# Causal attention stage: other places for the experts' pieces in batch one, and another order of copies, inverses and exponentials

### What does this kernel compute?

```python
def _L1_ffn_ref(x, ...):                       # runs twice: layers six and eight
    hid = _swiglu(fx @ w1_shared)
    for e in range(8):                         # top 2 of 8 weights are not zero
        routed_out = routed_out + wdense[:, e:e + 1] * (hid @ w2[e])
    return shared_out + routed_out

def _L1_attn_b_ref(x, w_qkv, w_out):           # 16 heads of 64, 256 tokens
    att = jnp.einsum('bhqd,bhkd->bhqk', q, k) * scale
    att = jnp.where(causal, att, -jnp.inf)
    att = jax.nn.softmax(att, axis=-1)
    y = jnp.einsum('bhqk,bhkd->bhqd', att, v)
    return jnp.einsum('bte,de->btd', y, w_out)
...
x = x + _L1_ffn_ref(_layernorm(x), ...)
x = x + _L1_attn_b_ref(_layernorm(x), ...)
x = x + _L1_ffn_ref(_layernorm(x), ...)
```

### Which lines change?

In batch one (`n == 0`) the eight steps of the experts' pieces go to other places: the first to the end of the start of the stage, the others to places 0, 2, 3, 5, 6, 8 and 9 instead of 1, 3, 4, 6, 7, 9 and 10. With that, odd pieces (ScalarE) stand at `side(3v)` and even ones (VectorE) at `side(3v+2)`; before, even ones stood at `side(3v)` and odd ones at `side(3v+1)`. In every visit of every batch, ScalarE copies the transposed probabilities of the second head before the second pair of exponentials; VectorE takes all four maxima before it inverts the last head of the next visit, and copies the first head before it inverts the first head of the visit after. Two waits of TensorE stand earlier to match.

```diff
@@ act_batch
             if far < B:
                 exps(far, VISIT * fv)
+            if near < B:
+                act_copy_pt(near, VISIT * nv + 1)
+            if far < B:
                 exps(far, VISIT * fv + 1)
             side(3 * v + 1)
-            if near < B:
-                act_copy_pt(near, VISIT * nv + 1)
@@ dve_batch
             if far < B:
                 maxima(far, VISIT * fv)
+            for s in range(1, VISIT) if far < B else ():
+                maxima(far, VISIT * fv + s)
             if near < B:
                 invert(near, VISIT * nv + 3)
-            for s in range(1, VISIT) if far < B else ():
-                maxima(far, VISIT * fv + s)
             side(3 * v)
             for i in odd[:1] if 0 < n < last else ():
                 dve_piece(n + 1, i)
-            if far < B:
-                invert(far, VISIT * fv)
             if near < B:
                 dve_copy_pt(near, VISIT * nv)
             if far < B:
+                invert(far, VISIT * fv)
                 invert(far, VISIT * fv + 1)
@@ build
-        g_in_d_start = dict(zip((0, 1, 3, 5, 7), steps((2, 3), range(5), (4, 5))))
-        g_in_d_first = dict(zip((0, 1, 3, 4, 6, 7, 9, 10), steps((2,), range(5, 9), (7,)) + steps((3,), range(5, 9), (7,))))
+        g_third_pair = steps((2,), range(5, 9), (7,)) + steps((3,), range(5, 9), (7,))
+        g_in_d_start = dict(zip((0, 1, 3, 5, 7, NPIECE - 1), steps((2, 3), range(5), (4, 5)) + g_third_pair[:1]))
+        g_in_d_first = dict(zip((0, 2, 3, 5, 6, 8, 9), g_third_pair[1:]))
@@ VectorE's program
             def in_d_first(s):
                 g_steps(g["dve_step"], g_in_d_first)(s)
-                if s == 7:
+                if s == 6:
                     g["measure"](2)
@@ TensorE's program
             def in_d_start(s):
-                g_steps(g["pe_step"], g_in_d_start)(s)
                 if s == NPIECE - 1:
                     g["wait_released"](3, 4)
+                    pe.wait_ge(d["act_pieces"], 6 * 2)
+                g_steps(g["pe_step"], g_in_d_start)(s)
             def in_d_first(s):
-                if s == 0:
-                    pe.wait_ge(d["act_pieces"], 6 * 2)
                 g_steps(g["pe_step"], g_in_d_first)(s)
-                if s == max(g_in_d_first):
+                if s == 10:
                     g["wait_piece"](3, 3)
```

### What did one profiled run look like?

One profiled execution on the slowest core, in us unless ns is written; L12 is line 12 of the kernel. 1 busy time (PEld: TensorE's weight loads), 2 busy tenths in 40 slices (PEclk: granted clock), 3 DMA queues, 4 the chain that ended last, 5 costly groups with the idle time before them and its releaser, 6 DMA issues.

```text
span 607.4 us, 12153 instructions; the slowest of 8 cores (603.4 to 607.4 us)
## 1 busy us (share of the span) xinstructions
PE 506.1 (83%) x4072; PEld 373.7 (62%) x4072; DVE 375.6 (62%) x1285; ACT 311.3 (51%) x892; POOL 249.8 (41%) x476
## 2 busy tenths in 40 slices
PE   0278999769878859999999997899787999998884
PEld 0155667555555647878878785467454868785562
DVE  7579999648765463645545458357655466656566
ACT  1068999822122217465556554336455666766423
POOL 7464330157542362725083001613255363545334
PEclk9999999897898869999999999899987999998978
DMA  7554030011000040802030000000000000000000
GB/s 193 112 168 87 14 46 1 2 49 48 1 2 3 1 52 15 177 25 40 1 54 2 1 2 1 1 0 2 1 2 2 0 2 2 2 2 1 1 18 17
DMA packets 22380, 17.44 MB, mean 29 GB/s; under 512 B 3488, under 2 KB 20912, under 8 KB 21808
## 3 DMA queue, kind: packets, MB, share of 16 engines
q1 hardware_dynamic: 22320, 16.68, 13.0%
HBM read 9.86 MB, written 0.52 MB: 17 GB/s over the span
## 4 chain that ended last, share of the span: by engine, by line
PE 61%; DVE 17%; ACT 8%; issue 6%; POOL 5%; SPq 1%; DMA 1%; ACTq 0%; POOLq 0%; DVEq 0%
PE banks L1526 8%; PE banks L1544 4%; PE banks L2245 4%; PE banks L2275 3%; PE banks L1534 3%; PE banks L2228 3%; PE banks L1762 3%; PE banks L520 3%; PE banks L2287 2%; PE banks L1561 2%; PE banks L2254 2%; PE banks L685 2%; PE banks L2231 2%; PE banks L533 2%; PE banks L1045 2%
## 5 line engine op out<-in xcount | busy, mean ns | idle before, releaser
L2008 POOL TENSOR_SCALAR r_pt<-r_pt,c_share 128x128 f32<-128x128 f32 (+1 forms) x128 | 52.8, 425 | 87.3 <-DVE c_share L2130 87.0
L1312 ACT ACTIVATE r_prob<-banks,r_nmax 128x256 f32<-128x256 f32 x128 | 51.6, 485 | 54.1 <-DVE r_nmax L1417 54.1
L1417 DVE TENSOR_REDUCE r_nmax<-banks 128x2 f32<-128x512 f32 x64 | 41.2, 685 | 47.3 <-PE banks L1534 44.1
L317 ACT ACTIVATE a_prob<-a_sc,a_nmax 128x256 f32<-128x256 f32 x128 | 55.8, 504 | 19.2 <-DVE a_nmax L403 19.2
L1526 PE MATMUL banks<-r_kt,r_spread 128*128 128x256 f32 x256 | 61.4, 383 | 0.0
L113 POOL TENSOR_SCALAR root<-moments 128x2 f32<-128x2 f32 x32 | 6.1, 191 | 130.1 <-DVE moments L146 119.5
L2042 ACT ACTIVATE r_pt<-r_pt,c_nmax 128x128 f32<-128x128 f32 (+1 forms) x128 | 56.6, 449 | 0.0
L403 DVE CUSTOM_DVE_ANT_0 a_sc<-banks,a_bias 128x256 f32<-128x256 f32 x128 | 48.1, 418 | 7.7 <-PE banks L510 7.3
L2121 DVE CUSTOM_DVE_ANT_0 r_pt<-banks,c_mask 128x128 f32<-128x128 f32 (+1 forms) x128 | 37.9, 352 | 21.3 <-PE banks L2245 20.4
L1526 PEld LDWEIGHTS banks<-r_kt,r_spread 128*128 128x128 f32 x256 | 46.9, 193 | 5.5
L520 PE MATMUL banks<-ident,a_prob 128*128 128x128 f32 x256 | 39.8, 280 | 7.6 <-ACT a_prob L317 3.1
(11 more groups left out here) (271 smaller groups left out, 1198.3 us busy)
## 6 DMA issues: line engine op xcount, KB each, us to landing
a_bias<-in_a_bias SPq DMA_DIRECT2D x4, 1024.0 KB, 8.2
a_stack<-a_parts SPq DMA_DIRECT2D x48, 64.0 KB
r_stack<-r_parts SPq DMA_DIRECT2D x48, 64.0 KB
x_stream<-in_x SPq DMA_DIRECT2D x4, 128.0 KB, 2.6
g_w<-in_g_w SPq DMA_DIRECT2D x1, 512.0 KB, 4.4
c_wq<-in_c_wq SPq DMA_DIRECT2D x1, 512.0 KB, 7.0
c_wk<-in_c_wk SPq DMA_DIRECT2D x1, 512.0 KB, 7.8
c_wv<-in_c_wv SPq DMA_DIRECT2D x1, 512.0 KB, 8.0
```

Of the source, the lines that this page charges most:

```text
L317: ins = act.activation(prob[:, at, qt, :], sc[:, at, qt, :], ACT.Exp, bias=nmax[:, at, qt:qt + 1], scale=-1.0)
L1312: ins = act.activation(prob[:, s % 4, i, :], ps_s[:, s % 4, i * SEQ:(i + 1) * SEQ], ACT.Exp, bias=nmax[:, s % 4, i:i + 1], scale=-1.0)
L1417: dve.tensor_reduce(nmax[:, s % 4, :], ps_s[:, s % 4].rearrange("p (i k) -> p i k", i=2), AX.X, ALU.min).then_inc(m_done, 1)
L2008: ins = pool.tensor_scalar(prob[:, at, span], prob[:, at, span], 0.0, share[:, at, t:t + 1], ALU.add, ALU.mult)
```

### What were the times without the change?

| | before |
|---|---|
| median of 3 runs | 610.86 us (610.3 to 621.52) |
| the profiled execution | 609.27 us, span 607.4 us |
| cores' spans | 603.4 to 607.4 us |
| granted TensorE clock, mean of a core | 0.934 to 0.948 |
| TensorE busy | 506.1 us (83%) |
| VectorE busy | 375.6 us (62%) |
| ScalarE busy | 311.3 us (51%) |
| GpSimd busy | 249.8 us (41%) |
| share of the chain that ended last: TensorE, VectorE, ScalarE, issue, GpSimd | 61%, 17%, 8%, 6%, 5% |

### What was expected?

The prediction took a chain through the experts' pieces, with no engine full, to bound the causal stage's first batch. Its terms, 1.5 - 4.8 - 0.6 = -3.9 us, gave 607.0 us, range 603.5 to 610.2 us.

### Faster or slower?

Run time went down by 1.5%.

The changed kernel takes 601.34 us (600.36 to 603.26, 4 runs). Its ratio to the kernel before is 0.9846, with a 95% interval of 0.9825 to 0.9866; of 610.86 us that is 9.4 us less, 8.2 to 10.7 us. The profiled execution took 600.45 us, with a span of 598.5 us; cores' spans are 594.6 to 598.5 us and their mean TensorE clock 0.945 to 0.959. In some executions the cores of one die show a lower granted clock and take some per cent longer: ratios and medians are of executions without that, and the one trace of such an execution, that of the last piece put back, is read on core 0 of the other die.

What follows compares the result with a forecast made beforehand.

Steps and rivals of the forecast that it cites:

- What bounds the batch: First batch of the causal stage: no engine is full; a chain through VectorE's add and ScalarE's scaling of experts' pieces bounds it.
- 1.2 us in each of four visits: First batch of the causal stage: expected gain per visit from shorter TensorE stands, -4.8 us in all.
- half of 2.5 us of standing: First batch: TensorE's two stands per visit, 1.09 + 1.43 = 2.5 us, should shrink by half but not vanish.
- The visit keeps both pieces: First batch: each visit still holds an even and an odd piece, one reason the 2.5 us of stands would not vanish.
- the forecast of 4.8: First batch: total gain expected from its four visits at 1.2 us each, -4.8 us.
- Ahead of the batch: Start of the stage: the first piece, 1.51 us of adds before the first copies, moves there and costs +1.5 us.
- The new order can win nothing: From batch two on: pieces are the attention's own and TensorE is always busy, so no gain there.
- busy in 16.0 of 16.0 us: From batch two on: TensorE's busy time as read from the profile, the ground for expecting no gain.
- The last batch: Chain passes through 1.06 us of exponentials ahead of the copy; the earlier copy gives 0.3 us in two visits, -0.6 us.
- the forecast's way to the other side: Later inverses feed GpSimd later; TensorE waits for probabilities in each of 14 visits, 0.4 us each; time about 612.5 us.

### Why was the prediction wrong?

I had forecast 607.0 us, 3.9 us less, with a range of 603.5 to 610.2 us; measured were 601.34 us and a ratio of 0.9846. The direction was right, the size less than half of the true one. **The main cause of the outcome** is that batch one of the causal stage went from 44.7 to 34.1 us: TensorE stands less for copies and adds that are tied to the experts' pieces, one piece has left the batch, and the granted clock stays at 1.00 in it. The edit that does most alone is ScalarE's copy of the second head ahead of the second exponentials: with it alone in the old kernel the ratio was 0.9899 (6.2 us), against 0.9846 for the whole.

- **What bounds the batch: right.** The forecast named a chain through VectorE's add, the piece's matmul, ScalarE's scaling and its copy to the last transposes. With the copy alone moved ahead of scaling, plain visits fell from 9.1 us (at full clock) to 8.0 us (the first to 7.5), although TensorE still stood 1.09 us for the add.
- **"1.2 us in each of four visits", half of 2.5 us of standing: this step failed.** For the three plain visits it was about right at full clock: TensorE stood 2.5 us in one before (1.1 and 1.4 us) and 1.4 us after (0.4 and 1.0 us), and a visit went from 9.1 to 8.0 us. It failed in two terms. The smaller is the fourth visit, which the forecast took to be like the others. It took 15.4 us before on the slowest core and 14.2 on one whose clock fell only there, and is 10.0 us now. At full clock, by the estimate below, it gained 2.8 us and not 1.2: TensorE stood 1.09 us for the add and 1.28 us for the scaled piece ahead of the output projection, and stands 0.63 us now; the other 1.1 us is mostly the matmul of a piece that is no longer there. "The visit keeps both pieces" is not so for this visit. With only the orders changed it took 13.3 us at full clock; with the last piece alone put back behind the exponentials it took 11.5 us.
- **The clock was left out, though the view by stretch showed it, and is the larger term.** In the old kernel it was 0.94, 0.82 and 0.83 in visits two to four of core 1. The same program took 9.1 us per plain visit on core 3 at 1.00, and 9.5 and 10.6 us on core 1: 1.8 us in the plain visits together. In the fourth visit core 3's projection took 5.23 us, against 3.84 us at full clock, and core 1's whole visit was 1.2 us longer than core 3's: 1.4 + 1.2 = 2.6 us. So about 4.4 of core 1's 10.6 us are clock, an estimate from these rows. The other 6.2 us (3.4 in the plain visits, 2.8 in the fourth) stand against the forecast of 4.8.
- **Ahead of the batch: the size right, in part by luck.** The forecast put 1.5 us for the first piece's adds alone, and the start of the stage grew by 1.7 us. The add made TensorE's stand for VectorE's copy grow by only 0.9 us, from 0.68 to 1.57 us; the rest is the piece's own matmul, 0.9 us from its start to that of the next one, which the sum had left out.
- **"The new order can win nothing" in batches two and three: true, but it costs.** They grew by 0.8 us each, 1.6 us that the sum lacked. The cause is ScalarE's order: with it put back they were 33.8 and 33.0 us as before. The rows behind "busy in 16.0 of 16.0 us" were of batch three only; in batch two TensorE had a stand of 0.81 us for GpSimd's probabilities (L2008).

A visit of batch three before; its scores start at 518.02 us:

```profile
516.61 0.49 ACT L2050 ACTIVATE r_pt<-banks 128x384 f32<-128x384 f32 x1
...
518.35 0.49 ACT L2050 ACTIVATE r_pt<-banks 128x384 f32<-128x384 f32 x1
...
519.53 1.52 PE L2275 MATMUL banks<-r_pt,c_v 128*64 128x256 f32 x16
```

And after; its scores start at 509.51 us:

```profile
508.10 0.49 ACT L2050 ACTIVATE r_pt<-banks 128x384 f32<-128x384 f32 x1 [1.01 <-PE banks L2254]
...
509.49 0.17 DVE L2131 RECIPROCAL c_share<-c_total 128x2 f32<-128x2 f32 x1 [1.09 <-ACT r_pt L2042]
...
510.16 0.55 DVE L2137 COPY r_pt<-banks 128x384 f32<-128x384 f32 x1
...
510.72 0.48 ACT L2050 ACTIVATE r_pt<-banks 128x384 f32<-128x384 f32 x1
...
511.29 1.52 PE L2275 MATMUL banks<-r_pt,c_v 128*64 128x256 f32 x16 [0.20 <-issue]
```

ScalarE now comes to the earlier copy 1.01 us before the transposes are there and stands, with the exponentials behind it. All that follows on ScalarE is 0.9 us late: its last copy before the values (L2275) ends 1.7 us after the scores begin, where it ended after 0.8 us. The values start 0.09 us behind that copy, so 1.78 us after the scores instead of 1.51 us, and the visit goes from 8.01 to 8.28 us. VectorE waits too, 1.09 us in the inverse, but its copy is done 0.6 us before the values start and costs nothing here. Three visits of batch three lose 0.27 us each in this way, and one of batch two.

In that visit of batch two the late exponentials also make the inverses 0.8 us late, and with them GpSimd. TensorE's stand for GpSimd's probabilities, before and after:

```profile
492.77 0.55 PE L2254 MATMUL banks<-ident,r_pt 128*128 128x128 f32 x3 [0.81 <-POOL r_pt L2008]
```

```profile
484.32 0.55 PE L2254 MATMUL banks<-ident,r_pt 128*128 128x128 f32 x3 [1.36 <-POOL r_pt L2008]
```

So the forecast's way to the other side (late inverses, GpSimd late, 0.4 us in each of 14 visits) did come about, in one visit, for 0.55 us, and from ScalarE's order and not from VectorE's, for which it was forecast: with both orders batch two took 34.6 us, with ScalarE's alone 35.1 us.

- **The last batch: about right.** 0.6 us was forecast; to its projection it is 0.4 us shorter by the medians of the cores (33.3 and 32.9 us). Where its clock was 1.00 it took 31.7 us with ScalarE's order put back (three cores) and 31.3 us with ScalarE's order new and VectorE's put back (seven cores), so 0.35 us are ScalarE's order. The first of its visits loses 0.37 us (8.84 to 9.21 us), and the rest gains 0.72 us. The chain that ended last, after, has the copy (L2050) ahead of the exponentials (L2042):

```profile
540.96 0.37 ACT r_pt L2050
541.33 0.72 ACT r_pt L2042 x3
```

- **The terms beside the measurement.** From the slowest core before to the slowest after, the span fell by 8.9 us: start of the stage +1.7, batch one -10.6, batches two and three +1.6, batch four to its projection -0.6 and the end -0.5. The remaining 0.5 us were won ahead of the stage, where nothing was changed.
- **What the parts are worth was not asked in the forecast.** They don't add up. With ScalarE's new order, moving the pieces alone makes the kernel slower (0.9899 to 0.9942, 2.6 us). Of that, 1.7 us is the start of the stage, which takes the first piece; the rest is in batch one, 39.2 to 39.3 us against 36.9 to 38.4. There the scaling comes first on ScalarE, the exponentials late, and VectorE's copy waits in line behind an inverse that needs them (2.21 us of waiting, TensorE stands 2.25 us), and the clock over the batch is 0.91. At full clock the batch would be no longer than with the pieces at their old places: the first visit took 8.6 us at 1.00, and three such with a fourth of 10.0 us make 35.9 us, an estimate. So by this estimate the loss in batch one is the clock's. With VectorE's copy ahead of that inverse, moving the pieces makes the kernel faster (0.9897 to 0.9846). On the old places, VectorE's order on top of ScalarE's changes nothing in the time (0.9899 and 0.9897).

With the pieces moved and VectorE's order old, the inverse holds up a copy whose own input had long been there. The Trainium skill, "Perfetto Trace Analysis", section "Tensor Engine Instruction", says that VectorE, ScalarE and GpSimd take their work strictly first in, first out. By that rule the trace agrees: with the pieces alone moved, the copy started at 451.07 us, straight behind the inverse at 450.99, while the transposes that it copies had run from 448.70 to 449.52 us and the values that read its buffer before had ended at 447.81 us.

What stays open: which of VectorE's two moves counts (the maxima ahead of the near inverse, or the copy ahead of the far one) was not run apart; the wait rows point to the second. VectorE's order alone in the old kernel was not run. That the clock stays at 1.00 because TensorE stands less is argued from the rows of all the kernels; no run changed the clock alone.

### What carries over to other kernels?

On an engine that takes its work in order, look for an operation whose input is ready and that stands behind one that waits; when another engine waits for it, moving it ahead can shorten every pass: here a plain visit by 1.1 us. But look at it in every stage that shares the code. Where the input is not yet ready, the engine now stands at the moved operation with work behind it: 1.01 us in batch three, and who waits for that work pays. When the steps of a change share one chain, their gains are not to be added: here one order gave 6.2 us alone, moving the pieces gave back 2.6 us on top of it (0.9942 against 0.9899), and the second order turned that into a gain. Read every visit of a repeated stretch, the last one too, before you multiply one visit's gain. And where the granted clock is under 1.00 in the stretch that gets denser, price the clock beside the stand.

### What did the runs show of the hardware?

The clock of TensorE fell on some cores and not on others in one execution of one program: in batch one of the old kernel two of eight cores took 41.7 us and six 44.7 to 44.8 us. What TensorE did before it fell on core 1 was a visit of 9.1 us with 6.57 us busy at 1.00 and no stand over 1.43 us; on core 3 three such visits kept 1.00, and the clock fell in the fourth (0.88, between the levels of 2.4 and 1.2 GHz). Visits of 8.0 us with 6.55 us busy kept 1.00 on core 3 in the changed kernel, and plain visits took 8.0 us on all eight cores. Behind such visits the cores could still differ: with ScalarE's order alone in the old kernel all cores had plain visits of 8.0 us or less, and the fourth took 13.3 us at 1.00 on four of them and 14.7 to 14.8 us on the others (core 3: 0.88). The Trainium skill, "TensorE: Matmul & The Clock Gate", section "What's actually happening", says that a hardware monitor throttles this clock by how busy the engine has been of late. By that rule the trace agrees: the denser visits kept the clock, and with the pieces moved and VectorE's order put back, where TensorE stands 2.25 us in a visit, it was 0.91 over the batch.
